# 64-wide attention: keys and queries read from PSUM in 128-row form and placed by transfers; values stored without gaps

### Which function is being tuned?

```python
def _L1_xattn_ref(input_Q, input_K, input_V, Wq, bq, Wk, bk, Wv, bv, Wo):   # input_Q = layernorm(x), input_K = input_V = context
    H, DK = 16, 64
    ...
    Q = _proj(input_Q, Wq, bq); K = _proj(input_K, Wk, bk); V = _proj(input_V, Wv, bv)
    scores = jnp.einsum('bhqd,bhkd->bhqk', Q, K) / np.sqrt(DK).astype(np.float32)
    attn = jax.nn.softmax(scores, axis=-1)
    context = jnp.einsum('bhqk,bhkd->bhqd', attn, V)
    context = context.transpose(0, 2, 1, 3).reshape(input_Q.shape[0], -1, H * DK)
    return jnp.einsum('bse,de->bsd', context, Wo)
x = x + _L1_xattn_ref(_layernorm(x, axis=-1), ctx_1024, ctx_1024, ...)
```

### What does the change do?

ScalarE and VectorE write the high and low parts of a whole chunk (128 rows) into small `fresh` tiles. SyncE then copies them by transfers into `k_hi`, `k_lo` and `q2`: six transfers a round of keys, four a round of queries. GpSimd no longer copies keys. The high part of a round waits until the round before it has been placed, and the scores wait for the placing. The values stand side by side, one instruction a round. In the first batch, the zeros of `k_lo` are written after the first reads, and placing waits for them; the prefetch of the next stage's weights is issued after the first batch's placings.

```diff
@@ the buffers
-        vb = sb("vb", [P, TB, (NCH - 1) * HPC * P + HPC * VSTEP])
+        fresh = {what: [sb(f"{what}_fresh_{n}", [P, CPR, S], F32R) for n in ("hi", "lo")] for what in "kq"}
+        vb = sb("vb", [P, TB, E])
+    COPIES = {"k": 6, "q": 4}
+        def placed(f, what, i):
+            return sem[f"{what}_placed{i}"], 16 * COPIES[what] * (f + 1)
@@ SyncE
             context(1)
+            def place(f, what, i):
+                sp.wait_ge(sem[what + "_lo"], f * NCH + (i + 1) * CPR)
+                hi, lo = fresh[what]
+                for half in range(2):
+                    own, other = rows(half)
+                    heads = slice(2 * CPR * i + half, 2 * CPR * (i + 1), 2)
+                    copies = [(k_hi, own, hi), (k_hi, other, hi), (k_lo, own, lo)] if what == "k" else [(q2, own, hi), (q2, other, lo)]
+                    for to, at, part in copies:
+                        sp.dma_start(to[at, heads, :].bitcast(F32), part[own, :, :].bitcast(F32)).then_inc(placed(f, what, i)[0], 16)
+            def places(b, more):
+                for s in range(NU):
+                    for name, f in rounds_at(s, b, more, delay=1):
+                        if name != "hT" and name[0] != "v":
+                            place(f, *name)
+                    if s == CTX_STEP and b + 2 < B:
+                        context(b + 2)
+            sp.wait_ge(sem["zeros"], 2)
+            for what in "kq":
+                place(0, what, 0)
+            places(0, True)
             n = prefetch.beside(sp, sem["wload"])
-            with sp.Fori(2, B) as f:
-                context(f)
+            for b in range(1, B - 1):
+                places(b, True)
+            places(B - 1, False)
@@ TensorE, scores
-                if qt == 0:
-                    pe.wait_ge(sem["k_lo"], b * NCH + c + 1)
-                    pe.wait_ge(sem["k_copy"], b * H + hh[1] + 1)
-                    pe.wait_ge(sem["q_lo"], b * NCH + c + 1)
+                if qt == 0 and c % CPR == 0:
+                    pe.wait_ge(*placed(b, "k", c // CPR))
+                    pe.wait_ge(*placed(b, "q", c // CPR))
@@ TensorE, weighted_values
-                        at = (2 * c + i) * P + i * HD
+                        at = (2 * c + i) * HD
@@ VectorE, low_part
-                for h in (2 * c, 2 * c + 1):
-                    own, other = rows(h)
-                    hi, lo, bias = (k_hi, k_lo[own, h, :], w.bk) if what == "k" else (q2, q2[other, h, :], w.bq)
-                    last = nc.vector.scalar_tensor_tensor(lo, ps_p[k][own, o * S:(o + 1) * S], bias[own, c:c + 1], hi[own, h, :].bitcast(F32),
-                                                          ALU.add, ALU.subtract)
+                (hi, lo), bias = fresh[what], (w.bk if what == "k" else w.bq)
+                nc.vector.scalar_tensor_tensor(lo[:, o, :], ps_p[k][:, o * S:(o + 1) * S], bias[:, c:c + 1], hi[:, o, :].bitcast(F32),
+                                               ALU.add, ALU.subtract).then_inc(sem[what + "_lo"], 1)
@@ VectorE, place_v
-                for c in range(BANK // P):
...
+                at = slice(half * BANK, (half + 1) * BANK)
+                nc.vector.tensor_tensor(vb[:, j, at], ps_p[k][:, :], w.bv[:, at], ALU.add).then_inc(sem["vb"], 1)
@@ ScalarE, high_part
-                for h in (2 * c, 2 * c + 1):
-                    own, other = rows(h)
-                    hi, bias = (k_hi, w.bk) if what == "k" else (q2, w.bq)
-                    last = nc.scalar.activation(hi[own, h, :], ps_p[k][own, o * S:(o + 1) * S], ACT.Identity, bias=bias[own, c:c + 1])
+                if o == 0:
+                    if c > 0:
+                        act.wait_ge(*placed(f, what, c // CPR - 1))
+                    elif not first(f):
+                        act.wait_ge(*placed(f - 1, what, NKQ - 1))
+                hi, bias = fresh[what][0], (w.bk if what == "k" else w.bq)
+                nc.scalar.activation(hi[:, o, :], ps_p[k][:, o * S:(o + 1) * S], ACT.Identity, bias=bias[:, c:c + 1]).then_inc(sem[what + "_hi"], 1)
@@ ScalarE, before the first batch
             weights_high("q")
+            for name in early:
+                read_round(0, name)
             act.wait_ge(sem["zeros"], 1)
...
-            for name in early:
-                read_round(0, name)
@@ GpSimd
-            def copy_k(f, chunks=range(NCH)):
...
-            nc.gpsimd.memset(vb[:, :, :], 0.0).then_inc(sem["zeros"], 1)
...
+            nc.gpsimd.memset(prob[:, :, :, :], 0.0).then_inc(sem["zeros"], 1)
+            with pool.Fori(0, B) as f:
+                norm_rstd(nc, pool, chip, sem, nb, TB, f)
```

More of the change, by code:

```diff
@@ L133, in head_attention @@
     LAG = 3
-    VSTEP = P + HD
     CPR = BANK // S
@@ L196, in head_attention @@
         sem = stage_semaphores(nc, chip, stage,
-                   "stats aggr veps rstd hn zeros proj0 proj1 proj2 out w_hi w_lo bq ctx ctx_hi ctx_lo hT_hi hT_lo k_hi k_copy k_lo "
-                   "q_hi q_lo vb score nmax prob rinv probn T probT pv oT xadd wload x x_rest")
+                   "stats aggr veps rstd hn zeros proj0 proj1 proj2 out w_hi w_lo bq ctx ctx_hi ctx_lo hT_hi hT_lo k_hi k_lo "
+                   "q_hi q_lo vb score nmax prob rinv probn T probT pv oT xadd wload x x_rest "
+                   "k_placed0 k_placed1 k_placed2 k_placed3 q_placed0 q_placed1 q_placed2 q_placed3")
         weights = {"k": (w.WkT, w.Wk_hi, w.Wk_lo), "q": (w.WqT, w.Wq_hi, w.Wq_lo), "v": (w.WvT, w.Wv_hi, w.Wv_lo)}
@@ L388, in low_part @@
                 k, o = rounds.index((what, c // CPR)) % NPB, c % CPR
-                for h in (2 * c, 2 * c + 1):
-                    own, other = rows(h)
-                    hi, lo, bias = (k_hi, k_lo[own, h, :], w.bk) if what == "k" else (q2, q2[other, h, :], w.bq)
-                    last = nc.vector.scalar_tensor_tensor(lo, ps_p[k][own, o * S:(o + 1) * S], bias[own, c:c + 1], hi[own, h, :].bitcast(F32),
-                                                          ALU.add, ALU.subtract)
-                last.then_inc(sem[what + "_lo"], 1)
+                (hi, lo), bias = fresh[what], (w.bk if what == "k" else w.bq)
+                nc.vector.scalar_tensor_tensor(lo[:, o, :], ps_p[k][:, o * S:(o + 1) * S], bias[:, c:c + 1], hi[:, o, :].bitcast(F32),
+                                               ALU.add, ALU.subtract).then_inc(sem[what + "_lo"], 1)
             def place_v(f, i):
-                if first(f) and i == 0:
-                    dve.wait_ge(sem["zeros"], 2)
                 dve.wait_ge(*projected(f, ("v", i)))
                 k, (half, j) = rounds.index(("v", i)) % NPB, divmod(i, TB)
-                for c in range(BANK // P):
[L403 to L409, removed]
+                at = slice(half * BANK, (half + 1) * BANK)
+                nc.vector.tensor_tensor(vb[:, j, at], ps_p[k][:, :], w.bv[:, at], ALU.add).then_inc(sem["vb"], 1)
             def read_round(f, name):
@@ L498, in high_part @@
                 k, o = rounds.index((what, c // CPR)) % NPB, c % CPR
-                for h in (2 * c, 2 * c + 1):
-                    own, other = rows(h)
-                    hi, bias = (k_hi, w.bk) if what == "k" else (q2, w.bq)
-                    last = nc.scalar.activation(hi[own, h, :], ps_p[k][own, o * S:(o + 1) * S], ACT.Identity, bias=bias[own, c:c + 1])
-                last.then_inc(sem[what + "_hi"], 1)
+                if o == 0:
[5 more added lines that the diff above has]
+                nc.scalar.activation(hi[:, o, :], ps_p[k][:, o * S:(o + 1) * S], ACT.Identity, bias=bias[:, c:c + 1]).then_inc(sem[what + "_hi"], 1)
             def read_round(f, name):
@@ L552, in _ @@
                 last = nc.scalar.copy(k_lo[other, :, :].rearrange("p (c h) s -> p c h s", h=2)[:, :, h, :],
-                                      vb[other, 0, 0:NCH * S].rearrange("p (c s) -> p c s", s=S))
+                                      prob[other, :, :, :].rearrange("p n i s -> p (n i) s"))
             last.then_inc(sem["zeros"], 1)
-            for name in early:
-                read_round(0, name)
             weights_high("v")
```

### What did one profiled run look like?

How to read it: one execution, slowest core, us unless ns; L and a number is a source line. 1 busy time by engine, 2 the same in 40 slices (tenths; PEclk the granted TensorE clock), 3 DMA queues, 4 the chain that set the end, 5 groups by cost and what they waited for, 6 DMA issues and landing times. The chain is left out here.

```text
span 1796.9 us, 29644 instructions
## 1 busy us (share of the span) xinstructions
PE 1442.5 (80%) x9554; PEld 1156.5 (64%) x9554; DVE 1158.8 (64%) x2645; ACT 897.5 (50%) x2069; POOL 559.2 (31%) x553
## 2 busy tenths in 40 slices
PE   3899855999999478898889887499955887787885
PEld 3566534888888466676667676489944676565553
DVE  4677545565565387876787676644457664578776
ACT  1466632443443376866686666155522543354541
POOL 2112001666565422211221112245412332125333
PEclk8899987999999799999999998599978898699987
DMA  4322153455555410000000003122254001222110
GB/s 123 124 85 85 38 186 107 120 129 152 128 128 126 119 40 1 6 6 6 0 6 6 0 1 140 42 67 77 69 173 146 1 0 42 72 72 80 55 51 24
DMA packets 93776, 127.28 MB, mean 71 GB/s; under 512 B 14768, under 2 KB 85424, under 8 KB 91120
## 3 DMA queue, kind: packets, MB, share of 16 engines
q1 hardware_dynamic: 68768, 89.85, 14.9%
q0 software_dynamic: 16032, 27.01, 7.0%
q10 hardware_dynamic: 8880, 9.17, 1.6%
HBM read 76.18 MB, written 24.12 MB: 56 GB/s over the span
## 5 line engine op out<-in xcount | busy, mean ns | idle before, releaser
L926 DVE TENSOR_REDUCE a_nmax<-a_s 128x2 f32<-128x512 f32 x256 | 171.0, 685 | 101.1 <-PE a_s L841 100.7
L1112 ACT ACTIVATE a_probT<-a_t 128x512 f32<-128x512 f32 x256 | 151.7, 601 | 166.1 <-PE a_t L845 139.0
L578 POOL TENSOR_TENSOR a_k_hi<-a_k_hi,a_k_lo 64x256 fp32r<-64x256 f32 x128 | 93.3, 729 | 324.5 <-ACT a_k_hi L502 314.9
L841 PE MATMUL a_s<-a_ka,a_qa 48*128 48x256 f32 x512 | 122.8, 340 | 47.3 <-DVE a_nmax L926 21.7
L841 PEld LDWEIGHTS a_s<-a_ka,a_qa 48*128 48x128 f32 x512 | 78.0, 200 | 107.4 <-issue 60.0
L515 ACT ACTIVATE a_prob<-a_score,a_nmax 128x256 f32<-128x256 f32 x256 | 119.3, 472 | 51.6 <-DVE a_nmax L422 50.2
L422 DVE TENSOR_REDUCE a_nmax<-a_score 128x2 f32<-128x512 f32 x128 | 88.2, 689 | 72.7 <-PE a_score L298 70.9
L845 PE MATMUL a_t<-a_qa,a_ka 50*128 50x256 f32 x512 | 122.2, 333 | 2.6 <-DMA a_qa<-a_m_lo 2.4
L1583 POOL DMA_INDIRECT x_rows<-f_hn,f_scatter_row x64 | 108.9, 1701 | 29.8 <-issue 18.9
L524 ACT COPY a_probT<-a_T 128x512 f32<-128x512 f32 x128 | 75.2, 589 | 79.0 <-PE a_T L306 77.5
L1540 ACT ACTIVATE f_gate<-f_gate 128x512 f32<-128x512 f32 x64 | 38.3, 598 | 147.8 <-PE f_gate L1372 120.7
(11 more groups left out here) (370 smaller groups left out, 4552.6 us busy)
## 6 DMA issues: line engine op xcount, KB each, us to landing
area_odd<-in_L_experts SPq DMA_DIRECT2D x15, 1536.0 KB, 7.8
a_ctxT<-in_ctxT SPq DMA_DIRECT2D x64, 128.0 KB, 2.6
a_ka<-a_k_hi SPq DMA_DIRECT2D x128, 64.0 KB, 2.6
a_qa<-a_q_hi SPq DMA_DIRECT2D x128, 64.0 KB, 2.6
area_odd<-in_L_W SPq DMA_DIRECT2D x2, 3072.0 KB, 11.4
a_ka<-a_k_lo SPq DMA_DIRECT2D x64, 64.0 KB, 2.6
a_qa<-a_q_lo SPq DMA_DIRECT2D x64, 64.0 KB, 2.6
pair_rows<-f_hn SPq DMA_DIRECT2D x8, 512.0 KB, 4.1
```

The lines of the kernel that those rows point to most:

```text
L578: nc.gpsimd.tensor_tensor(k_hi[other, h, :], k_hi[own, h, :].bitcast(F32), k_lo[own, h ^ 1, :].bitcast(F32), ALU.add).then_inc(sem["k_copy ...
L841: last_s = nc.tensor.matmul(ps_s[i][:, half, :], qa[rows, u % RING, j, half * P:(half + 1) * P], ka[rows, u % RING, j, :], start=True, sto ...
L926: nc.vector.tensor_reduce(nmax[:, u % 2, :, i * PPU + j], ps_s[i][:, :, :], AX.X, ALU.max, negate=True).then_inc(sem["nmax"], 1)
L1112: nc.scalar.activation(probT[:, t % NPT, i, :, :], ps_t[i][:, :, :], ACT.Exp).then_inc(sem["exp"], 1)
```

### How fast was the old version?

| | |
|---|---|
| Time, median of 3 runs | 1806.43 us (1796.82 to 1808.0) |
| The profiled execution, its own time | 1798.71 us |
| Its span, mean granted clock | 1796.9 us, 0.909 |
| The stage of the change | about 613 to 1100 us of the span |
| Busy in 740 to 800 us: PE, DVE, ACT, POOL | 51.98, 45.12, 42.67, 12.37 us |
| Granted clock in 740 to 800 us; DMA share, GB/s | 0.97; 0.01, 4 |
| Small SBUF to SBUF copies of another stage (64 KB) | 2.6 us from issue to landing |
| k_lo and q low parts, 690 to 1030 us | 174 instructions of 64x256, mean 483 to 484 ns |
| k_hi and q high parts, 690 to 1030 us | 172 instructions of 64x256, mean 467 to 471 ns |
| GpSimd's key copies, 690 to 1030 us | 87 of 64x256, mean 729 ns |
| Score matmuls begin | 629.23 us |

### What was predicted before the run?

VectorE was taken to pace reading steps, then TensorE at about 3.0 us. Seven batches at about 2.6 us gave 18 us less, the first batch lost 6 us net: 12 us less, 1794 us, range 1766 to 1820.

### What happened to the run time?

Change in run time: -2.6%.

| | before | after |
|---|---|---|
| Time, median | 1806.86 us (4 runs, 1796.82 to 1808.0) | 1759.38 us (4 runs, 1757.9 to 1763.7) |
| The profiled execution, its own time; its span | 1798.71; 1796.9 us | 1763.7; 1761.9 us |
| Ratio after to before | | 0.9743, 95% interval 0.9715 to 0.977 |
| Stage: first issue of SyncE to first scores | 15.85 us | 25.64 us |
| First issue to the addition of the first batch's output | 107.89 us | 109.68 us |

In the two traces the stage itself is 41.5 us shorter (the last three lines, summed). The gain lies in the steady batches, 59.5 against 52.3 us each (the six of the line before the last); the first batch loses 1.8 us.

The account below looks back on a forecast made before the run.

Parts of the forecast that it names:

- reads of 128 rows save about 1 us a round on each engine: Key and query rounds: two instructions replace four half-height ones on ScalarE and on VectorE, about 1 us less each.
- 8 x 0.6 = 5 us: Steady batches: eight key or query rounds a batch could each give 0.6 us, before the transfers take part back.
- 2.6 us a batch: Gain left after the transfers, from the four reading steps outside key rounds 0 to 2; seven batches: 18 us less.
- VectorE's 3.61 us: Steps reading a key or query round: VectorE sets the pace, one row maximum following the other after 3.61 us.
- TensorE's 3.0 us: The same reading steps after the change: TensorE then bounds such a step, at about 3.0 us.
- TensorE's side: TensorE busy 52 of 60 us a batch, waiting about 6.6 us for exponential, transposed-probability copy and normalised probabilities.
- the transfers hold the key rounds apart: Key round's high part to its placing: 0.95 + 1.0 + 2.5 + 2.6 = 7.1 us; ScalarE begins the next no sooner.
- the four reading steps from the first to the third of these rounds: Key rounds 0, 1 and 2 are two steps apart; these four steps stay near 3.55 us and give nothing.
- 6 us of loss: First batch: zeros, ten issues and a landing delay first scores about 7.5 us; net loss 6 us after wider reads.
- The way to slower: 128 KB transfers land 2.5 us later, key rounds 9.6 us apart, two stalls cost 5 us a batch; about 1835 us.
- GpSimd's copies were off the path: GpSimd's copies of the keys go with the change, but were held to be off the path; no gain given.

### Why was the prediction wrong?

The forecast was 1794 us in a range of 1766 to 1820; the kernel takes 1759.38 us. The main cause of the gain is the wide reading, on both engines: with 64-row halves put back on ScalarE and VectorE, and all else of the change kept, the kernel took 1857.35 us, 98 us more. By the same run the transfers cost 51 us beside reads in halves (1857.35 against 1806.65 us before); beside wide reads they cost less, as the waits for them are shorter then. A step, below, is the time from one row maximum of VectorE to the next, and a round is one bank of projected keys, queries or values.

- **That reads of 128 rows save about 1 us a round on each engine was right.** Four instructions took 1.92 us on ScalarE and 2.00 us on VectorE; two take 0.84 and 0.87 us. One 128-row instruction costs what a 64-row one did, 477 ns against 483 ns on VectorE. This agrees with the Trainium skill, VectorE: DVE Perf Modes, "Why `tensor_reduce` can't reduce along partition axis", by which VectorE streams along the free dimension and every partition is a lane of its own.
- **The step that failed is the worth of a round, "8 x 0.6 = 5 us", of which 2.6 us a batch were kept after the transfers; measured are 7.2 us a batch (357.05 against 313.73 us for six).** It took VectorE's 3.61 us as the length of a reading step, TensorE's 3.0 us as the floor, and the difference as the gain. Both ends were wrong. In the steps that no transfer now holds, ScalarE's high part, VectorE's low part and the probabilities' work stand in line, and these steps took up to 5.75 us and not 3.61. So a saving on each engine counts: with halves put back on ScalarE alone the kernel took 1804.75 us, 45 us more, on VectorE alone 1812.96 us, 54 us more, and on both 98 us more. And 3.0 us was no floor: where no transfer is in the way, the steps that read a round fell from 4.38 to 2.34, 4.61 to 2.38, 5.75 to 3.28 and 3.60 to 2.11 us, 2.1 us each on the mean, where 0.65 us had been put. (Two steps without such a read grew by 2.1 us together, as VectorE now waits for TensorE there.) No row was given for the 3.0 us; in two reading steps of the kernel before that VectorE held up, of 3.61 and 3.60 us, TensorE was busy 2.93 and 3.24 us. TensorE also moves work from step to step: one reading step held 37 matmuls in 4.37 us before and holds 22 in 2.34 us now, TensorE busy throughout both.
- **TensorE's side was counted too low.** The forecast counted 6.6 us of TensorE's idle time a batch, from three waits; all of it was 7.9 us, and 5.2 us of that went. It put a change of TensorE's busy time at nothing, but that fell from 52.1 to 49.8 us a batch. Before, TensorE worked little from 760 to 764 us of the trace and the granted clock then stood at 0.50, the 1.2 GHz level, for over 3 us; the five batches had clocks of 0.94 to 0.97. After, they have 0.97 to 1.00, as that pause is gone. A step that reads no round, in which the slow clock fell before, went from 4.03 to 2.00 us with it. In the kernel before, the 256-column score matmuls start 0.21 us apart at 0.50 (at 1009 us of the trace) and 0.12 us apart at 1.00 (at 769 us). The Trainium skill, TensorE: Matmul & The Clock Gate, "Wait — 56ns, not 53.3ns?", has the columns divided by 1.2 or 2.4 GHz, with 2.5 ns more at the higher clock, which for 256 columns is an estimate of 0.213 and 0.109 us; the trace agrees at the lower clock, and at the higher one it has about 0.01 us more.
- **That the transfers hold the key rounds apart was right, and so was its size.** Forecast were 7.1 us from one key round to the next, measured are 7.50 to 7.65 us. Its parts were off in both directions, and that the sum came out so close is in part luck: an issue takes 0.65 us and not 0.41 us, so six take 3.9 us and not 2.5, but the landing counts from the start of the sixth, after 3.25 us, and takes 2.4 us and not 2.6. The reads took 1.93 us, as forecast. That the four reading steps from the first to the third of these rounds gain nothing was right as well: they took 14.4 us together before and take 14.9 us now.
- **The first batch was mis-sized, 6 us of loss forecast and 1.8 us measured.** The scores do start late: 25.64 us after the stage's first issue and not 15.85, which is 9.8 us later, where 7.5 were forecast. But the rest of the way to the first output became 8.0 us shorter.
- **The way to slower, key rounds 9.6 us apart and 1835 us, did not come, but reads in halves bring it about.** With halves on both engines the rounds are 9.7 us apart and 5.5 us a batch are lost against the kernel before, close to the 5 us forecast; the kernel then takes 1857 us. (How the 1835 us were added up was not said; seven batches of 5 us on top of the 1794 give 1829 us.) There it came from longer reads ahead of the placing and not from slower landings.
- **That GpSimd's copies were off the path fits.** With no key copies on GpSimd and the values packed, but reads in halves, nothing of the gain is there, and no step but the two that wait for transfers differs by more than 0.25 us from the kernel before. With the values written by four instructions in place of one the time is 1759.34 us. Neither the copies nor the packing was changed alone.

Some 6 us of the 47.5 us stay without a place: the stage gives 41.5 us in the two traces. In six traces, those of before, after and the four experiments, the stage begins at 613.4 to 621.8 us, though nothing ahead of it was changed, so a part of this size cannot be placed. TensorE still waits 1.9 us a batch behind the second waiting key round; whether a second pair of tiles for the keys would remove that was not tried.

### What carries over to other kernels?

Where two engines hand a round to each other inside one step, count a saving on each, and do not take the longer of the two as the step. Do not take TensorE's busy time in a step that another engine holds up for its floor, as it does work of other steps there, and ask whether a pause that goes also brings back the full clock. When transfers place what an engine has written, check first that the engine's next round comes later than write, issues and landing together: here the change gained at a distance of 7.5 us, and at 9.7 us, with reads in halves, the kernel was 51 us slower than the old one.

### What did the runs show of the hardware?

- Issues of 128 KB from SBUF to SBUF, 64 partitions with two pieces each, kept SyncE's queue 0.61 us each at a spacing of 0.65 us; issues of 128 KB from DRAM over 128 partitions kept it 0.41 us.
- Transfers of 103 to 107 GB/s beside the work hardly lengthened the instructions of the engines: the exponential took 478 ns against 470 ns, the row maximum 688 ns against 689 ns.
- In the kernel before, TensorE's clock fell to half once in every one of the six batches from 700 to 1010 us, each time behind a pause of TensorE, and stood there for 3.4 to 6.8 us. In the kernel after, it did so in two of the five steady batches, for some 3.4 us, behind the wait for a placed key round.
